# One trip ahead in a gated linear attention layer: four decay buffers, copies after the decay, moments of x among the projections

## The diff under test

Dg has four buffers, one for each bank of scores, in place of two. ScalarE's order in a chunk is all of Dg, then the oT copy of the chunk before, then the q/k copies of the next chunk, in place of q/k copies, half of Dg, oT copy, other half; the q/k copies wait for TensorE's last use of the buffer and not for og. The moments of x of the next batch, and their root, go from chunk 0 to the projections before it (after piece 6); norm, transposes, narrow product and log-sigmoid of the next batch come one chunk earlier. GpSimd weighs k one chunk ahead. The loop over batches has one turn less, and the last of its turns is written out behind it, since no moments follow there.

```diff
-        Dg = [m.sb(f"Dg{j}", [P, G, P]) for j in range(2)]
+        Dg = [m.sb(f"Dg{j}", [P, G, P]) for j in range(HG)]
...
-        pieces = {2: prepared[0:2], 3: prepared[2:4], 4: prepared[4:6], 5: prepared[6:7], 6: prepared[7:9]}
+        pieces = {1: prepared[0:2], 2: prepared[2:4], 3: prepared[4:6], 4: prepared[6:7], 6: prepared[7:9]}
...
             first()
-            project(0, None)
-            with eng.Fori(0, B - 1) as b:
+            project(0, None, True)
+            with eng.Fori(0, B - 2) as b:
                 chunks(b, b)
-                project(b + 1, b)
+                project(b + 1, b, True)
+            chunks(B - 2, B - 2)
+            project(B - 1, B - 2, False)
             chunks(B - 1, Banks.LAST)
             last()
...
 # TensorE, chunks
-                            if c in (2, 3):
-                                turn_x(b + 1, key, 2 * c - 4)
-                                turn_x(b + 1, key, 2 * c - 3)
-                            elif c == 4:
+                            if c in (1, 2):
+                                turn_x(b + 1, key, 2 * c - 2)
+                                turn_x(b + 1, key, 2 * c - 1)
+                            elif c == 3:
                                 narrow(b + 1, key, 0)
                                 narrow(b + 1, key, 1)
-                            elif c == 5:
+                            elif c == 4:
                                 turn_z(b + 1, key)
                             elif c == 6:
                                 sum_f(b + 1, key)
...
 # ScalarE, copies
                     if c >= 3:
-                        a.wait_ge(e_og.sem, e_og.after(b, c - 3))
+                        a.wait_ge(*banks.filled(key, f"i{c - 3}"))
...
 # ScalarE, project
                     copies(b, key, 0)
+                    if more:
+                        root(b + 1)
...
 # ScalarE, chunks
                     for c in range(C):
-                        if c + 1 < C:
-                            copies(b, key, c + 1)
                         a.wait_ge(e_Fm.sem, e_Fm.after(b, c))
                         for r in range(HG):
                             n = c * G + r
-                            if n >= 2:
-                                a.wait_ge(e_A.sem, e_A.after(b, n - 2))
+                            if n >= HG:
+                                a.wait_ge(e_A.sem, e_A.after(b, n - HG))
                             else:
                                 a.wait_ge(e_A.sem, e_A.before(b))
...
-                            if c and r == 1:
-                                copy_intra(c - 1)
+                        if c:
+                            copy_intra(c - 1)
+                        if c + 1 < C:
+                            copies(b, key, c + 1)
                         if key is not Banks.LAST:
-                            if c == 0:
-                                root(b + 1)
-                            elif c in (2, 3):
-                                turned_x(b + 1, key, 2 * c - 4)
-                                turned_x(b + 1, key, 2 * c - 3)
-                            elif c == 4:
+                            if c in (1, 2):
+                                turned_x(b + 1, key, 2 * c - 2)
+                                turned_x(b + 1, key, 2 * c - 1)
+                            elif c == 3:
                                 narrowed(b + 1, key, 0)
                                 narrowed(b + 1, key, 1)
-                            elif c == 5:
+                            elif c == 4:
                                 log_sigmoid(b + 1, key)
...
 # GpSimd, chunks
+                    weigh_k(0)
                     for c in range(C - 1):
-                        weigh_k(c)
                         if c + 2 < C:
+                            weigh_k(c + 1)
                             mask(b, c + 2)
                         next_state(c)
...
 # VectorE, project
+                        if c == 6 and more:
+                            moments(b + 1)
...
 # VectorE, chunks
                             if c == 0:
-                                moments(b + 1)
-                            elif c == 1:
                                 inverse_root(b + 1)
                                 norm_x(b + 1, key, range(4))
-                            elif c == 2:
+                            elif c == 1:
                                 norm_x(b + 1, key, range(4, 8))
-                            elif c == 6:
+                            elif c == 5:
                                 decay(b + 1)
```

More of the change, by code:

```diff
@@ L1540, in turn, with project @@
                     last.then_inc(banks.full_sem(key, f"T{c}"), 1)
-                def project(b, key):
+                def project(b, key, more):
                     for c in range(C):
@@ L1825, in chunks @@
                                 h = HG * u + r
-                                last = a.activation(Dg[r % 2][:, u, :], Fr[c % RF][:, h, :], ACT.Exp, bias=sF[:, c * H + h:c * H + h + 1])
+                                last = a.activation(Dg[r][:, u, :], Fr[c % RF][:, h, :], ACT.Exp, bias=sF[:, c * H + h:c * H + h + 1])
                             last.then_inc(e_D.sem, 1)
-                            if c and r == 1:
-                                copy_intra(c - 1)
+                        if c:
+                            copy_intra(c - 1)
+                        if c + 1 < C:
+                            copies(b, key, c + 1)
                         if key is not Banks.LAST:
-                            if c == 0:
-                                root(b + 1)
-                            elif c in (2, 3):
-                                turned_x(b + 1, key, 2 * c - 4)
-                                turned_x(b + 1, key, 2 * c - 3)
-                            elif c == 4:
+                            if c in (1, 2):
+                                turned_x(b + 1, key, 2 * c - 2)
+                                turned_x(b + 1, key, 2 * c - 1)
+                            elif c == 3:
                                 narrowed(b + 1, key, 0)
                                 narrowed(b + 1, key, 1)
-                            elif c == 5:
+                            elif c == 4:
                                 log_sigmoid(b + 1, key)
@@ L2120, in chunks @@
                                 v.wait_ge(e_oT.sem, e_oT.after(b, c - 2))
-                            v.tensor_tensor(Ag[c % 2][:, r, :, :], banks.of(key, f"S{c}{r}")[:, :].rearrange("p (u t) -> p u t", u=G), Dg[r % 2][:, :, :],
+                            v.tensor_tensor(Ag[c % 2][:, r, :, :], banks.of(key, f"S{c}{r}")[:, :].rearrange("p (u t) -> p u t", u=G), Dg[r][:, :, :],
                                             ALU.mult).then_inc(e_A.sem, 1)
```

## What the kernel has to compute

```python
def _layernorm(x, axis=-1, eps=1e-05):
    m = jnp.mean(x, axis=axis, keepdims=True)
    v = jnp.var(x, axis=axis, keepdims=True)
    return (x - m) / jnp.sqrt(v + eps)
...
            def step(S, inp):
                qt, kt, vt, ft = inp
                S = jnp.exp(ft)[..., None, None] * S + kt[..., :, None] * vt[..., None, :]
                o = jnp.einsum('bhk,bhkv->bhv', qt, S)
                return (S, o)
...
        b, n, d = x.shape
        q = _silu(x @ Wq.T).reshape(b, n, H, HD)
        k = _silu(x @ Wk.T).reshape(b, n, H, HD)
        v = _silu(x @ Wv.T).reshape(b, n, H, HD)
        f = jax.nn.log_sigmoid(x @ Wf.T)
        k = k / jnp.maximum(jnp.linalg.norm(k, axis=-1, keepdims=True), EPS_NORM)
        o = _simple_gla(q, k, v, f).reshape(b, n, d)
        gate = jax.nn.sigmoid(x @ Wg1.T @ Wg2.T)
        o = o * gate
        mu = jnp.mean(o, axis=-1, keepdims=True)
        xc = o - mu
        var = jnp.mean(xc * xc, axis=-1, keepdims=True)
        o = xc / jnp.sqrt(var + EPS_LN) * ln_w
        return o @ Wo.T
...
    x = x + _L0_attn_b_ref(_layernorm(x, axis=-1), L0_attn_b_Wq, L0_attn_b_Wk, L0_attn_b_Wv, L0_attn_b_Wf, L0_attn_b_Wg1, L0_attn_b_Wg2, L0_attn_b_ln_w, L0_attn_b_Wo)
```

## The kernel as it stood

| what | value |
|---|---|
| median of three runs | 3735.67 us |
| the profiled execution, its time / its span | 3729.67 us / 3727.9 us |
| granted TensorE clock, mean | 0.873 |
| busy: TensorE, VectorE, ScalarE, GpSimd | 79%, 48%, 46%, 43% |
| one batch of the attention, root of o (ScalarE L1692) to the next: 2399.99 to 2544.45 | 144.46 us |
| of it, projections up to the last exp for wk: 2399.99 to 2438.74 | 38.75 us |
| ScalarE's copy of qT (L1754) for chunks 1 to 7 of that batch starts at | 2441.34, 2458.19, 2472.81, 2484.82, 2495.22, 2505.58, 2515.83 |
| ScalarE: Dg of one chunk (16 exps) / qT and kT copies / oT copy | 4.78 us / 0.38 and 0.84 us / 0.57 us |
| VectorE: Ag of one bank / one of o1, Um, the og steps | 0.69 us / 0.41 to 0.43 us |
| GpSimd: mask of one chunk's rows | 4.94 us |
| TensorE: turn of q and k / turn of oT, clock up | 0.79 us / 0.66 us |

### One profiled run, no edit

One profiled execution on the slowest core, in us unless ns is written; L12 is line 12 of the kernel. 1 busy time (PEld: TensorE's weight loads), 2 busy tenths in 40 slices (PEclk: granted clock), 3 DMA queues, 4 the chain that ended last, 5 costly groups with the idle time before them and its releaser, 6 DMA issues. The chain is left out here.

```text
span 3727.9 us, 49550 instructions
## 1 busy us (share of the span) xinstructions
PE 2950.2 (79%) x16692; PEld 2191.7 (59%) x16692; DVE 1784.3 (48%) x2682; ACT 1730.8 (46%) x3829; POOL 1597.1 (43%) x1408
## 2 busy tenths in 40 slices
PE   4888888888744999999557757766767465999998
PEld 2444444444444888888344544544545464888887
DVE  7999999999931101010255555555555431010100
ACT  5888888888643111111254554554555443111111
POOL 4988998889624111111153343443444333111111
PEclk7999999999955999999767878778778756999999
DMA  4662222222145211220231331322412235112210
GB/s 147 176 178 69 74 69 70 73 74 70 57 144 208 87 68 66 103 80 14 78 109 62 105 103 59 114 87 64 126 60 81 82 136 192 69 66 103 80 65 17
DMA packets 162078, 343.20 MB, mean 92 GB/s; under 512 B 16711, under 2 KB 110346, under 8 KB 153632
## 3 DMA queue, kind: packets, MB, share of 16 engines
q1 hardware_dynamic: 142656, 289.04, 23.8%
q0 software_dynamic: 17920, 50.50, 3.8%
q10 hardware_dynamic: 1248, 0.31, 0.0%
HBM read 228.87 MB, written 115.12 MB: 92 GB/s over the span
## 5 line engine op out<-in xcount | busy, mean ns | idle before, releaser
L660 POOL TENSOR_TENSOR ssm_hh<-ssm_hh,ssm_crep 128x1024 f32<-128x1024 f32 x256 | 605.3, 2367 | 123.5 <-DVE ssm_hh L821 118.9
L821 DVE TENSOR_TENSOR_SCAN ssm_hh<-ssm_Ad,ssm_slot 128x1024 f32<-128x1024 f32 x256 | 584.3, 2282 | 20.6 <-DVE ssm_slot L815 0.5
L398 PE MATMUL ssm_yps<-ssm_hh,ssm_diag 128*128 128x512 f32 x1024 | 503.7, 597 | 12.5 <-POOL ssm_hh L660 12.4
L534 ACT ACTIVATE ssm_vT<-ssm_xn,ssm_BT 128x256 f32<-128x256 f32 x960 | 407.5, 495 | 0.0
L388 PEld LDWEIGHTS ssm_slot<-g_ident,ssm_vT 128*128 128x128 f32 x2048 | 231.6, 142 | 291.8 <-DVE ssm_hh L821 142.0
L1873 POOL TENSOR_TENSOR gla_Fr<-gla_Fr,gla_later 128x512 f32<-128x512 f32 x256 | 320.7, 1284 | 126.5 <-DMA gla_Fr<-gla_frow 126.4
L388 PE MATMUL ssm_slot<-g_ident,ssm_vT 128*128 128x128 f32 x2048 | 298.8, 280 | 90.6 <-DVE ssm_hh L821 58.6
L524 ACT ACTIVATE ssm_Ad<-ssm_delta,ssm_negA 128x1024 f32<-128x1024 f32 x256 | 293.8, 1148 | 136.5 <-DVE ssm_hh L821 128.2
L1172 ACT ACTIVATE f1e_h<-f1e_psH 128x512 f32<-128x512 f32 x160 | 95.5, 597 | 494.1 <-PE f1e_psH L1140 494.1
L1172 ACT ACTIVATE f2e_h<-f2e_psH 128x512 f32<-128x512 f32 x160 | 95.5, 597 | 493.8 <-PE f2e_psH L1140 493.8
L1826 ACT ACTIVATE gla_Dg<-gla_Fr,gla_sF 128x128 f32<-128x128 f32 x1024 | 312.3, 388 | 23.4 <-ACT gla_kT L1756 12.3
(11 more groups left out here) (320 smaller groups left out, 4847.9 us busy)
## 6 DMA issues: line engine op xcount, KB each, us to landing
ssm_crep<-ssm_crows SPq DMA_DIRECT2D x128, 512.0 KB, 3.7
gla_Fr<-gla_frow SPq DMA_DIRECT2D x64, 1024.0 KB, 4.7
slots<-g_zero SPq DMA_DIRECT2D x54, 771.0 KB, 9.3
f1e_rows<-slots SPq DMA_DIRECT2D x40, 514.0 KB, 10.2
f2e_rows<-slots SPq DMA_DIRECT2D x40, 514.0 KB, 10.4
f1w<-in_W SPq DMA_DIRECT2D x16, 1024.0 KB, 7.8
f2w<-in_W SPq DMA_DIRECT2D x16, 1024.0 KB, 7.7
g_xres<-in_x SPq DMA_DIRECT2D x8, 1024.0 KB, 11.8
```

The source lines that it names most:

```text
L398: last = nc.tensor.matmul(yps[:, c, h * HALF:(h + 1) * HALF], diag[:, k, :], hh[t % RING][:, h * HALF:(h + 1) * HALF], start=(n == 0), sto ...
L534: ins = a.activation(vT[N % 2][:, q, :], xn[b % 2][:, q, :], ACT.Copy, scale=BT[b % 2][:, q % 2, q // 2, n:n + 1])
L660: p_.tensor_tensor(hh[t % RING][:, :], hh[t % RING][:, :], crep[N % 3][:, :], ALU.mult).then_inc(s_hc, 1)
L821: v.tensor_tensor_scan(hh[t % RING][:, :], Ad[t % 3][:, :], slot[t % 2][:, :], 0.0, ALU.mult, ALU.add).then_inc(s_h, 1)
```

## Measured

New time over old: 0.9507, so faster.

The changed kernel takes 3549.89 us (median; 3548.98 to 3551.81), the kernel before 3735.6 us beside it: ratio 0.9507, 95% interval 0.949 to 0.9523, a gain of 185.7 us.

What follows compares the result with a forecast made beforehand. Attention chunks were taken as bound by engines waiting in a ring, none full. Eight chunks at 77 us for 102, less 3 lost in projections, save 22 us in seven batches, 15 in the last: 169, giving 3570 us, range 3520 to 3640.

Steps and rivals of the forecast that it cites:

- ScalarE and VectorE wait for each other in a ring: Attention chunks before: no engine full; in a 10.4 us chunk ScalarE stands 2.3 us for og, then VectorE waits for Dg.
- the decay ahead of the copies, in four buffers, is part of the gain: Attention chunks after: the wait for og is gone and Dg runs ahead of Ag; no size of its own.
- a chunk costs 8.2 us by a ring over TensorE, and 8.4 on the mean with side work: Attention chunks after: the ring left on TensorE and ScalarE takes 8.2 us; eight chunks at about 8.4 us.
- The sum for the eight chunks: Attention, one batch: eight chunks at about 8.4 us, with start and tail, make 77 us in place of 102.
- the wait of 5.3 us for the sums of f mostly goes: Attention chunks: this 5.3 us wait mostly disappears, already counted inside the 77 us for eight chunks.
- the moments cost 4.2 us in the projections and lengthen them by 3: Projections: moments take about 4.2 us, VectorE's idle time absorbs 1.5, so 3 us are lost.
- seven batches save 22 us and the last one 15: Attention layer: net 22 us for each of seven batches, 15 for the last, which had no moments; 169 us together.
- The way to end slower: Projections and chunks: moments delay projections 8 us, the ring gives nothing; seven times 7 us more, 3785 us; slower 0.02.

Runs made afterwards that it cites:

- the halves: Each against the kernel before: the new order within a chunk alone, 3611.73 us; the moments and the early side work alone, 3615.1 us.

## Looking back

### Why the prediction was right, and where its sum was not

**The main cause.** The forecast was 3570 us, the measured time 3549.89. The time fell by 185.7 us for two reasons of like size, and a third part of the change takes some of it back. First, the moments of x and the rest of the next batch's side work moved out of the way of the chunks: alone, 112.2 us. Second, ScalarE's copies of q and k no longer wait until VectorE has written og of the chunk three before: added to that side work by itself, in the old order with two decay buffers, this one wait's removal took the kernel from 3615.1 to 3514.5 us, 100.2 us with each measured against the kernel before beside it; put back, with the copies first, it took the kernel with four buffers from 3519.4 to 3613.55 us. Third, ScalarE's new order, with the q/k copies and the oT copy behind the whole decay, costs: the changed kernel with both put back takes 3519.4 us in place of 3549.89 (30.5 us by the medians; 22 us if each is measured against the kernel before that ran beside it, 207.9 against 185.7). 112 + 97 (the mean of 100 and 95) - 22 makes 187. So the fastest kernel measured is not the changed one but the side work and the removed wait alone, 3514.5 us.

**That ScalarE and VectorE wait for each other in a ring, and that the wait for og closes it.** Right: taking that wait away, and putting it back, moved the time by 100 and 95 us. In the profile before ScalarE stood for og 72.3 us in four batches, 18 us for each:

```profile
ACT gla_qT L1754 <- DVE gla_gt L2110: 72.3, 20, 7.8
```

This row is of the kernel before, from its table of waits between 2111.41 and 2688.03 us. With the side work early and the old order kept, taking the wait away shortened a batch by 12.6 us on the mean of six (126.7 to 114.1) and the last one by 15.5. The forecast called the wait for og gone, but a second one stays that it did not mention: the oT copy waits for og of the chunk before, since oT has one buffer. In four batches of the changed kernel ScalarE stood 22.2 us there, for 10.1 before:

```profile
ACT gla_tv L1813 <- DVE gla_gt L2115: 22.2, 8, 3.0
```

**That the decay ahead of the copies, in four buffers, is part of the gain.** This step failed. The forecast spoke of "the wait for og gone and the decay ahead of Ag" as one thing. They are two, and only the first pays. Four buffers and k weighed ahead, with the wait in place, made 3613.55 us against 3615.1 without them, and with the wait gone 3519.4 against 3514.5: no gain either way. By the profiles, the copies behind the decay pay only where a batch has no side work (97.9 against 103.9 us in the last one) and cost 7.4 us where it has (120.5 against 113.1; the execution profiled with the copies first was 9.8 us faster than its median, so the cost is somewhat less).

**That a chunk costs 8.2 us by a ring over TensorE, and 8.4 on the mean with side work.** The sum for the eight chunks, 77 us against a measured 78.6, was near by luck, by two errors that cancel. A chunk without side work takes 6.7 us in the last batch, and ScalarE is busy for 6.4 of them: ScalarE is its limit, with less than the 7.2 us that the forecast gave it, and the ring over TensorE is the shorter one. The forecast had the scores at 2.1 and Ag times v at 1.9 us, from a stretch at the lower clock; in most chunks of the last batch they took 1.17 and 1.08, and even the chunk where they took 1.79 and 1.94 lasted 6.7. Only in the chunk that lasted 7.8 us did they hold ScalarE up, with both at full length and the scores 0.71 us late:

```profile
2742.33 2.09 PE L1624 MATMUL gla_bank<-gla_qT,gla_kT 32*128 32x128 f32 x32 [0.71 <-DVEq L2129]
2744.35 1.94 PE L1591 MATMUL gla_bank<-gla_Ag,gla_v 128*32 128x128 f32 x32
```
```profile
2746.35 0.60 ACT L1813 ACTIVATE gla_tv<-gla_bank 128x512 f32<-128x512 f32 x1 [0.97 <-PE gla_bank L1591]
```

A chunk with side work takes 10.4, 12.4, 12.9 and 10.7 us (chunks 1 to 4). The forecast saw that the turn back of oT has to wait for the q/k copies, because the PSUM bank eight uses back is theirs; but it counted a piece of side work only as 1.3 us more of ScalarE's own time. In fact the first piece of side work gets that very bank. It waits for the copies, which now come last in ScalarE's chunk, and the turn back, og and ScalarE's own copy of the side work follow in line. These rows of the changed kernel show it, the first two in chunk 3, where TensorE is idle 2.94 us until the release on line 1763 and ScalarE then 3.58 us for the product, the last two in chunk 4, where TensorE is idle 3.34 us:

```profile
2509.09 5.30 PE L1486 MATMUL gla_bank<-gla_xnT,gla_Wgf 128*48 128x512 f32 x8 [2.94 <-ACTq L1763]
```
```profile
2512.46 0.59 ACT L1711 ACTIVATE gla_small_rows<-gla_bank 48x512 f32<-48x512 f32 x1 [3.58 <-PE gla_bank L1486]
```
```profile
2521.97 2.63 PE L1496 MATMUL gla_bank<-g_ident,gla_small_rows 16*128 16x16 f32 x16 [3.34 <-ACTq L1763]
2524.53 1.11 PE L1611 MATMUL gla_bank<-g_ident,gla_tv 128*128 128x128 f32 x4
```

In four batches TensorE's matmuls stood 61.1 us for that release, and with the copies first not once. The Trainium skill, "PSUM — Partial Sum Buffer", section "Engine vs sequencer instructions", says that matmuls start and complete in program order; the rows agree, as the turn back, whose oT copy ran from 2519.90 to 2520.47, starts only behind the side work, at 2524.53. VectorE then stood for the turn back, 49.0 us in four batches after against 21.8 before:

```profile
DVE gla_th L2112 <- PE gla_bank L1611: 49.0, 19, 5.5
```

**That the wait of 5.3 us for the sums of f mostly goes.** Right: 1.72 us of it are left in the changed kernel's batch from 2434.61.

**That the moments cost 4.2 us in the projections and lengthen them by 3.** The cost was right (3.95 us), and the delay too: VectorE began its last piece 34.2 us after the root of o for 32.8, although ScalarE had begun that piece 1.55 us earlier, so the moments held VectorE back by 2.9 us. But the projections did not get longer, 38.80 us for 38.75. Half of the delay was met by an earlier start: piece 2 began 5.85 us after the root of o for 7.41, with the granted clock at 0.87 in the 5 us before that root for 0.63. The rest went into slack: ScalarE's logarithm of the norms had started 0.9 us after VectorE had them ready, and now starts at once (37.4 us after the root of o for 37.3). That the moments are cheaper there was put down to GpSimd's mask, which is not beside them. In chunk 0, before, the mask's four additions stood beside VectorE's small steps:

```profile
2452.26 4.94 POOL L1873 TENSOR_TENSOR gla_Fr<-gla_Fr,gla_later 128x512 f32<-128x512 f32 x4 [1.70 <-DMA gla_Fr<-gla_frow]
```
```profile
2452.38 1.17 DVE L1957 TENSOR_TENSOR g_mean<-g_st 128x8 f32 x1 [0.18 <-DVE g_st L1954]
2453.47 0.16 DVE L1959 TENSOR_TENSOR g_mean<-g_st 128x8 f32 x1
2453.55 1.23 DVE L1961 TENSOR_TENSOR g_mean<-g_st 128x8 f32 x1
2454.82 1.18 DVE L1963 TENSOR_SCALAR g_mean<-g_mean 128x8 f32<-128x8 f32 x1
```

Four of the steps on 8 columns took 1.12 to 1.23 us there, about one addition of the mask (1.24 us); in the projections each took 0.16 or 0.17. The Trainium skill, "SBUF — State Buffer", section "SBUF: two separate sides", says that VectorE and GpSimd share one pair of ports as an exclusive lock, held for the whole instruction, which a VectorE instruction needs if it has two inputs in SBUF while GpSimd's reads SBUF, or if it runs in a mode with two ports. The rows agree for the two slow steps with two inputs; the other two slow ones have one input, and no run here shows their mode, nor took the masks away to prove the cause.

**That seven batches save 22 us and the last one 15.** Measured: 19 in the first, 23.7 on the mean of the next six, 18.4 in the last, so 179.8 in the trace for the 169 forecast. The 22 us are right partly by luck as well: in the two batches read the chunks gave 23.2 us (101.8 to 78.6) for the 25 forecast, and the projections cost nothing for 3. The last batch is where the too slow ring (8.2 for 6.7 us) was mis-sized.

**The way to end slower.** The forecast's strongest way was that the moments hold back the projections by 8 us and that the copies behind the decay cost what og had cost. The second half of it did exist: the order with the copies last costs 22 to 31 us against the copies first, but not the whole gain. The first did not: the projections got no longer.

### What to carry to other kernels

Where engines wait for each other in a ring, find the one wait that asks for more than the buffer needs (here: the end of the consumer's last step, where TensorE's read was enough) and loosen that first; one such line was worth 100 us, nearly as much as moving all the side work, and more buffers gave nothing. Before an instruction is put later in one engine's order, see who gets the PSUM bank that it releases: if it is side work with the critical product queued behind, the delay goes round the whole ring. And test the parts of a change alone and taken out of the whole: here the halves summed to 228 us for a whole of 186, which said that they do not simply add, and putting one part back, ScalarE's order, showed that it was working against the rest.

### What was not expected of the hardware

- TensorE's clock made part of the difference between the orders. After the 2.94 us wait in chunk 3 the narrow product took 5.30 us with the granted clock at 0.57 in its first 2 us (2.4 GHz is 1, 1.2 GHz is 0.5); without the wait it took 3.63 us, with 1.00 over the 6.8 us around it. The clock accounts for the difference: over the 5.30 us it was 0.68 on the mean, and 5.30 x 0.68 makes 3.6. The chunks as a whole had 0.68 before, 0.78 after, and 0.82 with the wait's removal and the side work alone. This wait of TensorE was thus paid for twice, in 2.94 us of idle time and in 1.67 us of slower matmuls.
- The one turn of the batch loop that is written out behind it took 113.6 us in the changed kernel, where the turns in the loop took 120.1 to 125.0. At the start of a turn TensorE stood 4.77 us with nothing that the profile shows to wait for, in the written out turn 1.71 us for ScalarE, and its clock over the batch was 0.88 for 0.85. With the moments and the side work alone the same turn took 123.2 us for a mean of the loop's five of 127.4, with the moments alone 132.7 for 134.9. No run here wrote out a turn by itself, so how much of this is the jump and how much the clock stays open; it is some 2 to 8 us of the whole.
